# Graph network kernel on Trainium2: preparing the next group's features during the readout instead of during the last recurrent step

**Profiler page.** The page is one execution under the profiler, slowest core; times in us unless marked ns, Lnnn a source line. Parts: engine busy times, 40 slices in busy tenths (PEclk is TensorE's granted clock), DMA queues, the critical chain, the costliest instruction groups (busy, mean ns, idle before and its releaser), DMA issues. The chain is left out here.

```text
span 2696.3 us, 36503 instructions
## 1 busy us (share of the span) xinstructions
PE 2251.5 (84%) x7534; PEld 1230.1 (46%) x7534; DVE 1810.9 (67%) x3162; ACT 1360.2 (50%) x2429; POOL 1666.9 (62%) x1678
## 2 busy tenths in 40 slices
PE   6999999999999999999935555549996998688886
PEld 2444444444444444444423333326663665454544
DVE  4666565666666566566537777759995998566664
ACT  5766676776677677667612322215452444122222
POOL 3335665565666556565267777747765774666775
PEclk9999999999999999999966666669998999888888
DMA  3445554444434444444234434412221222111211
GB/s 118 128 120 114 110 130 121 119 129 118 123 116 132 119 121 127 119 124 118 89 88 115 117 109 114 114 44 54 56 54 37 61 56 51 41 43 47 50 48 43
DMA packets 263787, 251.74 MB, mean 93 GB/s; under 512 B 67112, under 2 KB 203329, under 8 KB 263738
## 3 DMA queue, kind: packets, MB, share of 16 engines
q1 hardware_dynamic: 203490, 206.22, 27.1%
q0 software_dynamic: 59200, 44.60, 7.6%
q10 hardware_dynamic: 1048, 0.40, 0.1%
HBM read 84.79 MB, written 166.80 MB: 93 GB/s over the span
## 5 line engine op out<-in xcount | busy, mean ns | idle before, releaser
L1439 PE MATMUL bank<-arena,Whh 128*128 128x500 f32 x1800 | 862.7, 600 | 46.4 <-DVE arena L981 29.8
L730 POOL TENSOR_TENSOR arena<-arena 128x500 f32<-128x500 f32 x300 | 373.4, 1245 | 484.1 <-ACT arena L1239 480.7
L1439 PEld LDWEIGHTS bank<-arena,Whh 128*128 128x128 f32 x1800 | 304.0, 191 | 430.6 <-DVE arena L981 243.2
L824 POOL DMA_INDIRECT work<-h_rows,row_stage x300 | 399.3, 1331 | 139.8 <-POOL row_stage L821 69.9
L966 DVE SCALAR_TENSOR_TENSOR bank<-bank,bias_h,arena 128x500 f32<-128x500 f32 x300 | 224.1, 747 | 334.4 <-PE bank L1439 294.3
L777 POOL DMA_INDIRECT arena<-h_rows,row_stage x200 | 255.5, 1278 | 94.4 <-issue 48.5
L1545 PE MATMUL bank<-work,Wet 128*128 128x500 f32 x600 | 274.4, 602 | 24.5 <-DVE work L1112 24.5
L1234 ACT ACTIVATE arena<-bank,bias_g 128x500 f32<-128x500 f32 x300 | 203.8, 679 | 144.1 <-PE bank L1439 144.1
L977 DVE SCALAR_TENSOR_TENSOR bank<-arena,bank 128x500 f32<-128x500 f32 x300 | 202.9, 676 | 40.4 <-ACT bank L1220 38.0
L1413 PEld LDWEIGHTS bank<-ident,arena 128*125 128x125 f32 x1200 | 174.4, 188 | 117.9 <-issue 116.6
L1239 ACT ACTIVATE arena<-bank,bias_g 128x500 f32<-128x500 f32 x300 | 204.4, 681 | 37.6 <-PE bank L1439 33.2
(11 more groups left out here) (183 smaller groups left out, 4106.3 us busy)
## 6 DMA issues: line engine op xcount, KB each, us to landing
h_rows<-arena SPq DMA_DIRECT2D x100, 448.0 KB
h_rows<-arena SPq DMA_DIRECT2D x200, 224.0 KB
arena<-in_x SPq DMA_DIRECT2D x100, 224.0 KB
out<-arena SPq DMA_DIRECT2D x100, 224.0 KB
h_rows<-work SPq DMA_DIRECT2D x75, 224.0 KB
work<-slot_type SPq DMA_DIRECT2D x25, 250.0 KB, 4.2
work<-slot_dst SPq DMA_DIRECT2D x24, 250.5 KB, 3.5
h_rows<-zero_rows SPq DMA_DIRECT2D x25, 224.0 KB
```

The costliest lines, as they stand in the source:

```text
L730: p.tensor_tensor(Keep[:, l % 2, :], Zg[:, l % 2, :], Fd[:, par * LANES + l, :] if s == 0 else Hd[:, l, :], ALU.mult).then_inc(d_keep, 1)
L824: p.indirect_dma_start(HG[:, b, j * D:(j + 1) * D], None, h_rows[t], bass.IndirectOffsetOnAxis(ap=row_stage[:, b, 0, j:j + 1], axis=0),).t ...
L1439: m.matmul(banks[3 * b + k][:, 0:T], Whh[:, k, :], state, start=True, stop=True).then_inc(d_mm, 1)
```

**Old kernel.**

| what | value |
|---|---|
| median of 3 runs | 2695.45 us (2695.34 to 2695.67) |
| the profiled execution | 2698.1 us, span 2696.3 us |
| PE busy over the span | 2251.5 us (84%) |
| DVE, ACT, POOL busy | 1810.9, 1360.2, 1666.9 us (67%, 50%, 62%) |
| mean granted TensorE clock | 0.912 |
| PE busy from 1020 to 1080 us (dense stage) | 57.34 of 60.00 us, clock 1.00 |
| ACT, DVE busy in the same stretch | 44.88, 36.87 of 60.00 us |

**Computes.**

```python
h = relu(layernorm(x))
x = x + attention(h, edges)               # zero for a node without edges
h = features = relu(layernorm(x))
for _ in range(3):
    a = segment_sum(t[etypes, src], dst)  # zero for a node without edges
    gi, gh = a @ W_ih.T + b_ih, h @ W_hh.T + b_hh
    r, z = sigmoid(ir + hr), sigmoid(iz + hz)
    n = tanh(in_ + r * hn)
    h = (1 - z) * n + z * h
gate = sigmoid(concat([h, features]) @ i_w.T + i_b)
x = x + gate * (h @ j_w.T + j_b)
```

**Patch.** The last step no longer holds scaling, turn-ins or copies. In the readout, ScalarE scales lane l ahead of lane l's gate and copies the features of lane l-1 behind it; TensorE turns in lane l at the end of lane l. The stores of the pairs are issued between the readout's output stores. In the first group, a set of small index transposes (`slot_columns`) moves behind the last turn-in.

```diff
-        NORM_AT = 8
@@ SyncE, group
-                        if s == 2 and not last:
-                            store_pairs(g + 1, 1 - par, l)
-                for l in range(LANES - 1):
-                    store_out(g, l)
+                for l in range(LANES):
+                    if not last:
+                        store_pairs(g + 1, 1 - par, l)
+                    if l:
+                        store_out(g, l - 1)
@@ VectorE, group
-                    if l == 2 and isinstance(g, int) and g == 0:
+                    if l == 3 and isinstance(g, int) and g == 0:
                         slot_columns()
@@ ScalarE, group
                         dense_unit(g, par, s, l)
-                        if NORM_AT <= s * LANES + l < NORM_AT + LANES and not last:
-                            dense_norm(g + 1, 1 - par, s * LANES + l - NORM_AT)
-                        if s == STEPS - 1 and l >= 2 and not last:
-                            feature_copy(g + 1, 1 - par, l - 2)
+                if not last:
+                    dense_norm(g + 1, 1 - par, 0)
                 tanh_of(g, STEPS - 1, LANES - 1)
                 for l in range(LANES):
                     b = l % 2
+                    if l and not last:
+                        dense_norm(g + 1, 1 - par, l)
                     act.wait_ge(d_mm, mm_count(g, STEPS, l, 0))
                     need(act, d_q, g * LANES + (l - 1))
                     a.activation(Gt[:, b, :], banks[3 * b][:, 0:T], ACT.Sigmoid, bias=ibias[:, 0:1]).then_inc(d_gate, 1)
-                    if l < 2 and not last:
-                        feature_copy(g + 1, 1 - par, l + 2)
+                    if l and not last:
+                        feature_copy(g + 1, 1 - par, l - 1)
+                if not last:
+                    feature_copy(g + 1, 1 - par, LANES - 1)
@@ TensorE, group
-                        if s == STEPS - 1 and l >= 2 and not last:
-                            turn_in(g + 1, 1 - par, l - 2)
...
                     m.matmul(banks[3 * b + 1][:, 0:T], Wj[:], Hd[:, l, :], start=True, stop=True).then_inc(d_mm, 1)
-                    if l < 2 and not last:
-                        turn_in(g + 1, 1 - par, l + 2)
                     if l >= 1:
                         readout_rows(g, l - 1)
-                    if l == 1 and isinstance(g, int) and g == 0:
-                        slot_columns()
+                    if not last:
+                        turn_in(g + 1, 1 - par, l)
+                if isinstance(g, int) and g == 0:
+                    slot_columns()
```

**Predicted.** TensorE sets the dense stage's pace, though not alone: recurrent units wait for VectorE. 0.17 us more in each of 24 groups, 4 us, and about 2 us once in the first group gave 2701 us, range 2693 to 2707.

**After the run.** Run time stayed within half a per cent, up by 0.32%.

| | before | changed |
|---|---|---|
| median of 7 runs each | 2695.34 us (2693.81 to 2696.90) | 2704.64 us (2698.93 to 2705.48) |
| ratio to the kernel before | 1 | 1.0032, 95% interval 1.0020 to 1.0043 |
| the profiled execution and its span | 2698.1 us, 2696.3 us | 2704.96 us, 2703.2 us |
| start of the next group, readout start to readout start | 52.48 us | 52.73 and 52.81 us in turn |

The changed kernel is 9.3 us slower, which is 0.3%: little, but the interval of the ratio excludes 1. The last row is read from the timelines, in the groups between 395 and 1240 us, where nothing else disturbs the rhythm.

The account below looks back on a forecast made before the run.

Parts of the forecast that it names:

- TensorE's pace in the recurrent steps: End of the last step: without two turn-ins of 0.43 us each, the readout starts at 709.81 instead of 710.38.
- The loop itself: Recurrent steps: a unit's last pair of matmuls waits for VectorE's state update two units back, some 0.4 us a unit.
- Each lane waits about 0.27 us for the bank: Readout, three lanes: turn-in to gate, ScalarE operation and copy to next turn-in take 3.63 to 3.67 us against TensorE's 3.39.
- A group becomes 0.17 us longer: Whole group: the next group starts at about 723.73 instead of 723.56; over 24 groups 4 us.
- the readout, forecast 0.74 us longer: Readout with all four turn-ins: first turn-in after 2.52 us, three lanes of 3.65, 0.45 for the last turn.
- The first group pays about 2 us once: End of the first group: index transposes wait for the last feature copy, about 2 us once, an estimate.
- The scalings fit into ScalarE's gaps: ScalarE: the scaling itself, 1.5 us a lane, fits into the gaps.
- The strongest way not to be slower: Readout: ScalarE frees the bank 0.2 to 0.3 us sooner, lane waits vanish, about 2691 us; chances 0.13 faster, 0.41 same.

Follow-up runs that it names:

- a second comparison: The changed kernel timed again with no edit, beside the kernel before on one chip: 2703.91 us beside 2695.91, ratio 1.0036 (1.0023 to 1.0049).

**Why the prediction was right, and where its sizes were off.**

The change made the kernel 9.3 us slower (2695.34 to 2704.64 us, ratio 1.0032, 1.0020 to 1.0043). The forecast was 2701 us, slower, within 2693 to 2707. The main cause is an order on ScalarE: all four transpositions of the next group now stand in the readout and share one PSUM bank, and the copy that frees the bank comes behind the lane's gate, which waits for that lane's matmuls. Each of three lanes takes 3.64 us where TensorE's own work takes 3.39. With that copy put ahead of scaling and gate, and nothing else touched, lanes came to 3.39 us and the kernel measured 2690.26 us beside 2705.48 of the kernel before. By the traces a group takes 0.29 us longer, 7 us over 24 groups, and the first group pays 1.4 to 3.1 us more; together 8.4 to 10.1 us, where 9.3 and, in a second comparison, 8.0 us were measured.

- *TensorE's pace in the recurrent steps is set through a loop with VectorE, so two turn-ins inside the last step cost less than their own length there, and taking them out starts the readout 0.57 us earlier.* The size came out, partly by luck. From a group's first unit to its readout it took 38.71 and 38.82 us in turn instead of 39.30, about 0.53 us less. But the scalings left the last step as well, and the forecast had no term for that: with the scalings alone put back there, the same stretch took 38.87 and 38.98 us. So 0.16 us of the saving comes from the scalings and only some 0.37 from the rest. The loop itself is in the trace. The forecast said that no row calls its wait idle; the row of the weight load for a unit's last pair of matmuls does, here in the kernel before:

```profile
741.39 0.30 PEld L1439 LDWEIGHTS bank<-arena,Whh 128*128 128x128 f32 x2 [0.91 <-DVE arena L981]
```

- *Each lane waits about 0.27 us for the bank; lanes of 3.63 to 3.67 us.* Right: 3.63 and 3.64, with 3.71 or 3.72 for one lane in every second group. The transpose behind the wait started 0.73 us after the copy did, against 0.78 taken from the kernel before.
- *A group becomes 0.17 us longer.* Right in sign, too small: 0.29 us (52.77 against 52.48). The steps saved 0.53 us instead of 0.57, and the readout, forecast 0.74 us longer, became 0.82 us longer (14.00 against 13.18). Up to the first turn-in, three equal lanes and a last turn-in without a wait make 13.88 (2.52, three times 3.64, 0.44); the rest is lost at the end of the readout. It goes with the kernel's loop over pairs of groups: the two readouts where this loop is left, at 1240 and 1292 us, take 13.85. What holds TensorE in the loop was not settled. Over 24 groups 0.29 makes 7 us instead of 4.
- *The first group pays about 2 us once for the index transposes behind the last copy.* Right in kind; the size lies between two measured ones. From the first group's readout to the second's it took 53.36 us in the kernel before, and 55.02 and 56.70 in two executions of the changed one: 1.4 and 3.1 us more, the 0.29 of every group taken off. The difference is the clock: behind the two waits the same six matmuls took 2.62 us at a granted clock of 1.00 in one, and 4.31 us in the other, where the mean over 5 us was 0.66. The forecast had no term for the clock. With the transposes moved into the last recurrent step the kernel measured 2700.58 us beside 2703.91 of the changed kernel.
- *The scalings fit into ScalarE's gaps.* Right for the readout: they end before each gate's matmuls do. With the scalings alone put back into the last step, lanes stayed at 3.63 us and the ratio to the kernel before at 1.0031 (1.0020 to 1.0041).
- *The strongest way not to be slower: the bank comes free 0.2 to 0.3 us sooner, the lane waits vanish, about 2691 us.* It did not happen in the change, but it is what the reordered copy brought about: 15 us under the kernel before, more than the 4 us named. The mechanism was right and the 2691 mis-added. By the forecast's own terms, 0.17 us less three waits of 0.27 is 0.64 us less a group, some 15 us over 24 groups, less the 2 us of the first. Measured was 0.66 us a group (52.48 to 51.82).

So moving scalings, turn-ins and copies out of the last step is worth 0.66 us a group when the bank is emptied in time, and costs 0.29 when it is not. With the copy ahead of the gate and the index transposes in the last step, the kernel measured 2676.46 us beside 2695.91, 0.71% under the kernel before.

**What to carry to other kernels.**

When transposes share one bank, put the copy that empties it at the first place in the evacuating engine's order where its input is ready, ahead of anything that waits for younger matmuls: here that was two lines in ScalarE's program and worth some 0.9 us in a group of 52.8. Price a move into a "free" stretch as a chain from buffer to buffer (producer, consumer in its engine's order, producer again), not by the idle time of the engines: with the scalings back in the last step ScalarE had 2.48 us of idle time in a lane and the lane was not one bit shorter. Price what a move leaves behind as well: the scalings cost nothing where they went and gave back 0.16 us a group where they left. Read matmul starts, since a wait of 0.2 us hides under a modelled end; the views of waits and of idle time name no such wait of a matmul in the changed kernel's readout.

**What the runs showed of the hardware that was not expected.**

- Two pauses of 0.77 and 0.88 us on TensorE, with three small transposes between them, stood in four traced executions. In two of them the granted clock fell behind the pauses (means of 0.66 and 0.69 over 5 us, and 4.31 us for the six matmuls that followed), in the other two it stayed at 1.00 (2.62 and 2.61 us). What decides between the two was not tried.
- Copies on ScalarE that ran 0.58 and 0.63 us let the waiting transpose start 0.73 and 0.78 us after their own start, while the copy's successor on ScalarE started after 0.47: here the next operation of the same engine overlaps the end of the one before, and the consumer on another engine waits it out.
